# A fused two-layer kernel whose chunk loop is written out, with TensorE's branch on the weights taken once

## The chip, the cores and the metric

The kernel runs on one core of one Trainium2 chip. The metric is the time on the device, in microseconds (us), as the median of several executions of one launch. A profile is one further execution recorded by the hardware profiler; its own time stands beside its span in the table below.

The core has five engines that each run their own instruction stream and meet only at semaphores: TensorE (PE, with the weight loads shown apart as PEld), VectorE (DVE), ScalarE (ACT), GpSimd (POOL) and SyncE (SP), which here only issues DMAs.

## The reference

The input x is 64 batches x 64 channels x 512 features. All other inputs are weights and two lists of indices.

```python
# layer 0: a 64x64 mix of the channels, chosen per batch, then a gated FFN with ternary weights
y = einsum('bct,bcd->bdt', x, mix_w[idx0])
g = (y @ gate_w.T) * gate_s ; u = (y @ up_w.T) * up_s          # 512 -> 1408
x = x + ((silu(g) * u) @ down_w.T) * down_s                    # 1408 -> 512
# layer 1: a linear layer with a low-rank adapter chosen per batch, then a quantised linear layer
h = x @ W.T + scale[idx1] * ((x @ A[idx1].T) @ B[idx1].T)
s = max(amax(|h|, per token), eps) / 127
x = x + (clip(round(h / s)) * s) @ ternary(weight).T + bias
```

The FFN weights are ternary numbers in float32. The kernel splits the activations in a high and a low part, held as the type F32R, and multiplies both. It tests at run time whether the FFN weights have low bits. If they have none, TensorE reads its operands as F32R (the exact branch); otherwise it takes the other branch, whose products read the same tiles as float32. With this case's inputs the exact branch is the one that runs.

## The kernel before

The tokens (64 batches x 64 channels = 4096) are cut into 8 chunks of 512 (CHUNKS = 8, TOK = 512). The FFN's inner width of 1408 is cut into 11 tiles of 128 (TILES = 11). Everything of a chunk stays on chip; the weights are loaded once, during chunk 0, through three staging buffers, tested, and kept in `ffn0`.

Each engine's stream has the same shape:

1. Chunk 0 of the FFN, written out. On TensorE it runs over seven groups of tiles, (0), (1), (2), (3), (4, 5), (6, 7), (8, 9, 10). For each group TensorE waits for its flag, loads it to a register (`low_bits`) and branches: `with pe.If(low_bits == 0): tiles(True)`, `with pe.Else(): tiles(False)`. The code of both branches lies in the program one behind the other. The last group also holds the mix of chunk 1 (`mix()`) and the last two down products.
2. The loop `Fori(1, CHUNKS - 1)`, a hardware loop over the chunks 1 to 6 with the number of the chunk in a register. Each pass works on the FFN of chunk c and, between its tiles, on layer 1 of chunk c - 1. On TensorE the body again holds a branch with `chunk(c, False, True)` and `chunk(c, False, False)` behind it (lines 687 to 691 of the old file).
3. The last chunk, `chunk(CHUNKS - 1, True, exact)`, written out once, with a branch of its own on TensorE.
4. A tail, written out: layer 1 of the last chunk, in blocks of 128 tokens (lines 698 and following on TensorE).

The order of the work on TensorE is written out by hand. In one chunk it is: gate and up products of tile i (`gate`, `up`: 16 products of 128x512), the down products of tile i - 2 (`down`: 8 products), and in between, ahead of tile 3, the adapter and linear products of the chunk before (`adapter_down`, `h_base`, `h_adapt`), and ahead of tile 7 its quantised products (`ffn_tile`). The last three steps of a chunk are the mix of the next chunk (line 441, 128 products of 64x64), and the down products of tiles 9 and 10, 16 products of 128x512. Then the next chunk begins with gate(0), which waits for `y_lo_done`: ScalarE and VectorE have by then to split the result of the mix into `y_hi` and `y_lo` (lines 794 and 901).

VectorE does in each pass: `x1` and `x1_low` of the chunk before, then for each tile `hidden` (line 910) and `hid_low` (line 916), with the masking, the maximum, the scaling, the quantising and the results of the chunk before in between, and `y_low` of the next chunk at the end. Ahead of the loop it makes once the mask and the constants (`make_mask`, lines 1060 to 1080). ScalarE does the silu (line 800), the high parts (lines 809, 822, 794) and the copies of h (line 813). GpSimd does one reduction over the partitions per chunk.

SyncE's stream has all large loads. Ahead of its loop it issues, among others, `load_mix(1)`, the writing back of the split adapters (`keep_split`) and then `load_own(0)`: for each of 8 batches one load into `a_own` (line 337) and two into `b_own` (lines 342 and 344). `adapter_down` of chunk 0, which TensorE runs in the first pass of the loop, waits for all 8 of `a_own`. In its loop `steady(c, False)` loads rows and mix weights of chunk c + 1, the adapters of chunk c, stores the output of chunk c - 1 and loads the columns of chunk c.

Semaphores only count up. In the loop the value waited for is computed from the register of c; outside of it it is a literal.

Line numbers of the profile are those of the kernel that it was taken of. Line 476 is the product inside `split_products`, which all gate, up and down products share, told apart by the tile they write: `banks` for gate and up, `accs` for down.

Of the kernel before, what the change touches and what calls it, by code (L numbers as in the profile page):

```python
# [40 lines left out]
def adaln_ffn_kernel(nc, x_rows, x_cols, mix_idx, adapter_idx, mix_w, ffn0_w, vectors,  # L41
# [3 lines left out]
    TILES = ffn0_w.shape[1]  # L45
    KD = D // P
# [3 lines left out]
    CHUNKS = BATCHES // NB  # L50
# [28 lines left out]
    with ExitStack() as ctx:  # L79
# [3 lines left out]
        def sem(name):  # L83
            return ctx.enter_context(nc.semaphore(name))
# [159 lines left out]
        w_lo_done = sem("w_lo_done")  # L244
# [63 lines left out]
        def _(sp):  # L308
# [102 lines left out]
            def steady(c, last):  # L411
                if not last:
                    sp.wait_ge(mix_done, (c + 1) * KD)
                    load_mix(c + 1)
                sp.wait_ge(h_done, c * KD)
                load_own(c)
                store(c - 1)
                for m in range(KD):
                    sp.wait_ge(stored[m], c * 16)
                    load_cols(c, m)  # L420

            with sp.Fori(1, CHUNKS - 1) as c:
                steady(c, False)
            steady(CHUNKS - 1, True)
            c = CHUNKS - 1
# [9 lines left out]
        def _(pe):  # L435
# [20 lines left out]
            def mix_ready(c):  # L456
                pe.wait_ge(xr_in, c * 16)
                for pair in range(PAIRS):
                    pe.wait_ge(mixw_in[pair], (c + 1) * 2 * 16)
                pe.wait_ge(silu_done, c * TILES)  # L460
                pe.wait_ge(hid_done, c * TILES)
# [9 lines left out]
            def split_products(psum, lhs, hi, lo, exact, first, last):  # L471

                n = len(lhs)
                for k in range(n):
                    for part in (hi[k], lo[k]):
                        mm = pe.matmul(psum, lhs[k][exact], part if exact else part.bitcast(F32),  # L476
                                       start=first and k == 0 and part is hi[k],
                                       stop=last and k == n - 1 and part is lo[k])
                return mm

            def weight(i, which, k):

                w = ffn0[:, i, which, k * P:(k + 1) * P]
                return w.bitcast(F32), w
# [11 lines left out]
            def first_gate_up(exact):  # L496

                for ready, ys, done in ((y_hi_done, ys_hi, False), (y_lo_done, ys_lo, True)):
                    for n, k in enumerate(Y_ORDER):
                        pe.wait_ge(ready, n + 1)  # L500
                        for which, finished in ((0, gate_done), (1, up_done)):
                            mm = pe.matmul(bank[which][:], weight(0, which, k)[exact],
                                           ys[k] if exact else ys[k].bitcast(F32),
                                           start=(n == 0 and not done), stop=(n == KD - 1 and done))
                            if n == KD - 1 and done:
                                mm.then_inc(finished, 1)

            def up(i, b, exact):
                split_products(bank[b][:], [weight(i, 1, k) for k in range(KD)], ys_hi, ys_lo, exact,
                               True, True).then_inc(up_done, 1)  # L510

            def down(c, i, exact, mix_behind=False):

                pe.wait_ge(hid_lo_done, c * TILES + i + 1)
                for m in range(KD):
                    if mix_behind and m == KD - 1:
                        mix_ready(c + 1)
                    mm = split_products(acc[m][:], [weight(i, 2, m)], [hid_hi[:, i % (LAG + 1), :]],
                                        [hid_lo[:, i % (LAG + 1), :]], exact, i == 0, i == TILES - 1)
                    if i == TILES - 1:  # L520
                        mm.then_inc(acc_done, 1)
                if i < TILES - 1:
                    mm.then_inc(down_tile, 1)
# [133 lines left out]
            for group in GROUPS:  # L657
                i0, i1 = group[0], group[-1]
                pe.wait_ge(flag_done, i1 + 1)
                pe.wait_ge(tile_kept, i1 + 1)  # L660
                low_bits = pe.value_load(flags[0:1, i1:i1 + 1].bitcast(I32))

                def tiles(exact):
                    for i in group:
                        if i > 1:
                            pe.wait_ge(hid_done, i - 1)
                        if not exact:
                            pe.wait_ge(raw_in[i], 16)
                        if i == 0:
                            first_gate_up(exact)  # L670
                        else:
                            a, b = gate(i, exact)
                            up(i, b, exact)
                        if i >= LAG:
                            down(0, i - LAG, exact, i == TILES - 1)
                    if i1 == TILES - 1:
                        mix()
                        for i in range(TILES - LAG, TILES):
                            down(0, i, exact)
                with pe.If(low_bits == 0):  # L680
                    tiles(True)
                with pe.Else():
                    tiles(False)

            pe.wait_ge(w_lo_done, KD + 2)
            with pe.Fori(1, CHUNKS - 1) as c:
                with pe.If(low_bits == 0):
                    chunk(c, False, True)
                with pe.Else():
                    chunk(c, False, False)  # L690
            with pe.If(low_bits == 0):
                chunk(CHUNKS - 1, True, True)
            with pe.Else():
                chunk(CHUNKS - 1, True, False)

            c = CHUNKS - 1

# [87 lines left out]
        def _(act):  # L787
# [76 lines left out]
                    for k in (2 * (i - 7), 2 * (i - 7) + 1):  # L864
                        act.activation(w_hi[:, k, :], w_stage[:, k, :], ACT.Copy).then_inc(w_hi_done, 1)
            y_high(1, banks)
            with act.Fori(1, CHUNKS - 1) as c:
                chunk(c, False)
            chunk(CHUNKS - 1, True)
            x1_high(CHUNKS - 1)  # L870
# [26 lines left out]
        def _(dve):  # L897
# [225 lines left out]
            y_low(1, banks)  # L1123
            make_mask()

            with dve.Fori(1, CHUNKS - 1) as c:
                chunk(c, False)
            chunk(CHUNKS - 1, True)
            c = CHUNKS - 1
# [26 lines left out]
        @block.gpsimd  # L1156
        def _(pool):
            def max_all(n, toks):
                pool.wait_ge(wsum_all, 1)
                pool.wait_ge(amax_done, n + 1)  # L1160
                pool.partition_all_reduce(amax_all[:, toks], amax[:, toks], P, RMAX).then_inc(amax_all_done, 1)  # L1161

            pool.memset(silu_warm[:], 0.0).then_inc(warm_zero, 1)
            pool.memset(pe_warm, 0.0).then_inc(warm_zero, 1)
            pool.memset(reduce_warm[:], 0.0).then_inc(reduce_ready, 1)
            pool.dma_start(vecs[:], vectors).then_inc(small_in, 16)
            pool.dma_start(ad_i[:], adapter_idx.rearrange("(a b) -> a b", a=1).broadcast_to([P, BATCHES])
                          ).then_inc(small_in, 16)
            pool.dma_start(scal[:], scalings.rearrange("(a b) -> a b", a=1).broadcast_to([P, P // RANK])
                          ).then_inc(small_in, 16)  # L1170
            pool.wait_ge(reduce_ready, 1)
            pool.partition_all_reduce(reduce_warm[:], reduce_warm[:], P, RMAX).then_inc(reduce_ready, 1)
            for i in range(TILES):
                pool.wait_ge(tested, i + 1)
                pool.partition_all_reduce(flags[:, i:i + 1], inexact_to[:, i:i + 1], P, RMAX).then_inc(flag_done, 1)
            pool.wait_ge(wsum_done, 1)
            pool.partition_all_reduce(wsum[:, 1:2], wsum[:, 0:1], P, RADD).then_inc(wsum_all, 1)
            pool.iota(part_i[:, 0:1], pattern=[[0, 1]], base=0, channel_multiplier=1).then_inc(iota_done, 1)
            pool.iota(nums_i[:], pattern=[[1, P // RANK]], base=0, channel_multiplier=0).then_inc(iota_done, 1)
            pool.iota(slot_i[:], pattern=[[0, BATCHES // HALF], [1, HALF]], base=0, channel_multiplier=0  # L1180
                      ).then_inc(iota_done, 1)
            pool.iota(ident_i[:], pattern=[[1, P]], base=0, channel_multiplier=-1).then_inc(iota_done, 1)

            pool.wait_ge(reduce_ready, 2)
            pool.partition_all_reduce(reduce_warm[:], reduce_warm[:], P, RMAX).then_inc(reduce_ready, 1)
            with pool.Fori(1, CHUNKS - 1) as c:
                max_all(c - 1, slice(0, TOK))
            max_all(CHUNKS - 2, slice(0, TOK))

# [47 lines left out]
```

## Time and profile before

| | before |
|---|---|
| median of 3 runs | 669.19 us (669.14 to 669.85) |
| the profiled execution | 669.39 us |
| its span, first to last instruction | 667.6 us |
| mean granted TensorE clock | 0.997 |
| TensorE busy | 652.6 us, 98% |
| VectorE busy | 371.3 us, 56% |
| ScalarE busy | 206.1 us, 31% |
| mean DMA rate | 78 GB/s |

The time of an execution is a little more than its span (669.39 against 667.6), since it takes in the start and end of the program. A busy share alone says only which engine has the most work. What an engine waits for, and which chain of work ends last, stands in the chain of waits; a stretch of it called "issue" is time in which the engine waited for nothing that the profile shows, neither data nor a semaphore.

The profile also lists DMA queues. Besides the queues that move data there are two whose kind is "instruction": they move the program itself, piece by piece, from memory to the engines.

### The profile page before, as it was taken

The page shows a single profiled execution, that of the slowest core. Times are in us where ns is not written, and L with a number is a line of the kernel's source. Part 1 is how long each engine was busy: PE and PEld are TensorE (multiplying, and loading weights), DVE is VectorE, ACT ScalarE, POOL GpSimd, SP SyncE. Part 2 cuts the span into 40 slices and gives each one's busy share as a digit, 9 for nine tenths or more (in the row PEclk, how much of TensorE's full clock was granted, in tenths as well). Part 3 has the DMA queues.
Part 4 walks back from the last instruction along what each step waited for, and adds up shares of the span by engine and source line. Part 5 has one row for each costly group of instructions (what it writes and reads, how often), then busy time and mean ns, then how long its engine had stood idle before and what let it go on. Part 6 is the DMA issues. An engine that isn't in the chain of part 4 may idle for free.

```text
span 667.6 us, 11216 instructions
## 1 busy us (share of the span) xinstructions
PE 652.6 (98%) x3973; PEld 531.9 (80%) x3980; DVE 371.3 (56%) x483; ACT 206.1 (31%) x319; POOL 21.1 (3%) x35
## 2 busy tenths in 40 slices
PE   6999999999999999999999999999999999999996
PEld 4788788787887888878888788887888788887884
DVE  3877745836268261772618545285544746258366
ACT  3663331224221252212422124221422124221251
POOL 2100001000010000100001000000001000010000
PEclk8999999999999999999999999999999999999999
DMA  7684532422034220440205411153102430034202
GB/s 259 217 321 155 85 99 38 90 95 73 1 48 96 75 71 0 66 131 23 71 1 77 141 35 35 16 78 126 66 5 31 63 126 1 0 49 86 88 2 64
DMA packets 94415, 51.86 MB, mean 78 GB/s; under 512 B 75282, under 2 KB 78370, under 8 KB 94130
## 3 DMA queue, kind: packets, MB, share of 16 engines
q1 hardware_dynamic: 93826, 50.55, 29.5%
q10 hardware_dynamic: 464, 0.85, 0.4%
q8 instruction: 21, 0.34, 0.2%
q0 software_dynamic: 96, 0.05, 0.1%
q14 instruction: 8, 0.07, 0.0%
HBM read 41.73 MB, written 9.70 MB: 77 GB/s over the span
## 4 chain that ended last, share of the span: by engine, by line
PE 95%; DVE 1%; SPq 1%; issue 1%; DMA 1%; ACT 0%; POOL 0%; DVEq 0%; ACTq 0%
PE banks L476 47%; PE accs L476 24%; PE banks L527 4%; PE banks L528 4%; PE banks L529 4%; PE banks L567 4%; PE banks L441 2%; PE banks L539 2%; PE banks L559 1%; PE banks L558 1%; PE banks L707 1%; PE accs L707 0%; DMA mixw<-mix_w 0%; SPq L289 0%; DVE y_lo L901 0%
## 5 line engine op out<-in xcount | busy, mean ns | idle before, releaser
L476 PE MATMUL banks<-y_hi,ffn 128*128 128x512 f32 x696 | 272.6, 392 | 2.5 <-issue 1.8
L476 PE MATMUL banks<-y_lo,ffn 128*128 128x512 f32 x696 | 271.0, 389 | 0.0
L476 PEld LDWEIGHTS banks<-y_hi,ffn 128*128 128x128 f32 x696 | 130.7, 188 | 31.2 <-issue 3.7
L476 PEld LDWEIGHTS banks<-y_lo,ffn 128*128 128x128 f32 x696 | 130.7, 188 | 26.9
L476 PE MATMUL accs<-hid_hi,ffn 128*128 128x512 f32 x352 | 137.8, 392 | 0.0
L476 PE MATMUL accs<-hid_lo,ffn 128*128 128x512 f32 x352 | 137.0, 389 | 0.0
L910 DVE SCALAR_TENSOR_TENSOR hid<-banks,vecs,gated 128x512 f32<-128x512 f32 x88 | 65.1, 740 | 92.8 <-PE banks L476 92.7
L809 ACT ACTIVATE hid_hi<-hid 128x512 fp32r<-128x512 f32 x88 | 55.6, 632 | 182.2 <-DVE hid L910 161.2
L800 ACT ACTIVATE gated<-banks,vecs 128x512 f32<-128x512 f32 x88 | 60.5, 687 | 132.4 <-PE banks L476 132.1
L916 DVE TENSOR_TENSOR hid_lo<-hid,hid_hi 128x512 fp32r<-128x512 f32 x88 | 60.9, 692 | 66.8 <-ACT hid_hi L809 66.8
L476 PEld LDWEIGHTS accs<-hid_hi,ffn 128*128 128x128 f32 x352 | 66.1, 188 | 14.1
L476 PEld LDWEIGHTS accs<-hid_lo,ffn 128*128 128x128 f32 x352 | 66.1, 188 | 13.5
L955 DVE TENSOR_REDUCE per_token<-h 128x512 f32<-128x2048 f32 x7 | 26.6, 3804 | 79.2 <-ACT h L813 79.2
L527 PE MATMUL banks<-x_hi,w_hi 128*128 128x512 f32 x112 | 43.8, 391 | 0.0
L528 PE MATMUL banks<-x_lo,w_hi 128*128 128x512 f32 x112 | 43.8, 391 | 0.0
L529 PE MATMUL banks<-x_hi,w_lo 128*128 128x512 f32 x112 | 43.6, 389 | 0.0
L813 ACT ACTIVATE h<-banks 128x512 f32<-128x512 f32 x28 | 16.0, 596 | 64.4 <-PE banks L559 64.4
L1161 POOL PARTITION_ALL_REDUCE per_token<-per_token x7 | 12.5, 1788 | 515.7 <-DVE per_token L955 515.7
L822 ACT ACTIVATE x_hi<-xc 128x512 fp32r<-128x512 f32 x32 | 20.2, 633 | 18.0 <-DVE xc L935 17.5
L901 DVE TENSOR_TENSOR y_lo<-banks,y_hi 128x512 fp32r<-128x512 f32 x28 | 18.7, 689 | 12.1 <-ACT y_hi L794 11.2
L529 PEld LDWEIGHTS banks<-x_hi,w_lo 128*128 128x128 f32 x112 | 21.0, 188 | 4.5
L567 PE MATMUL banks<-q,qw 128*128 128x512 bf16 x105 | 23.8, 379 | 0.5
(138 smaller groups left out, 525.3 us busy)
## 6 DMA issues: line engine op xcount, KB each, us to landing
xc<-x_cols SPq DMA_DIRECT2D x32, 256.0 KB, 3.6
b_own<-b_split SPq DMA_DIRECT2D x128, 64.0 KB, 2.3
out<-xc SPq DMA_DIRECT2D x32, 256.0 KB, 2.1
xr<-x_rows SPq DMA_DIRECT2D x7, 1024.0 KB, 5.4
a_own<-a_split SPq DMA_DIRECT2D x64, 64.0 KB, 2.4
xc<-ffn_w SPq DMA_DIRECT2D x4, 768.0 KB, 4.2
w_stage<-ffn_w SPq DMA_DIRECT2D x3, 768.0 KB, 5.5
h<-ffn_w SPq DMA_DIRECT2D x3, 768.0 KB, 4.7
```

The source lines that it names most:

```text
L476: mm = pe.matmul(psum, lhs[k][exact], part if exact else part.bitcast(F32), start=first and k == 0 and part is hi[k], stop=last and k == n ...
L527: pe.matmul(psum, whi, hi, start=first, stop=False)
L528: pe.matmul(psum, whi, lo, start=False, stop=False)
L529: return pe.matmul(psum, wlo, hi, start=False, stop=last)
L567: mm = pe.matmul(psum, qw[:, k, m * P:(m + 1) * P], q[:, k, toks], start=(k == 0), stop=(k == KD - 1))
L800: act.activation(gated[:, i % 2, :], bank[2 * (i % 2)][:], ACT.Silu, scale=gs[:, i:i + 1]).then_inc(silu_done, 1)
L809: act.activation(hid_hi[:, i % (LAG + 1), :], hid[:, i % 2, :], ACT.Copy).then_inc(hid_hi_done, 1)
L822: act.activation(x1_hi[:, m, :], xc[:, m, :], ACT.Copy).then_inc(x1_hi_done, 1)
L901: dve.tensor_tensor(by_batch(y_lo[:, t, :]), y_psum(psum, t), by_batch(y_hi[:, t, :].bitcast(F32)), ALU.subtract).then_inc(y_lo_done, 1)
L910: dve.scalar_tensor_tensor(out=hid[:, i % 2, :], in0=bank[2 * (i % 2) + 1][:], scalar=us[:, i:i + 1], in1=gated[:, i % 2, :], op0=ALU.mult ...
L916: dve.tensor_tensor(hid_lo[:, i % (LAG + 1), :], hid[:, i % 2, :], hid_hi[:, i % (LAG + 1), :].bitcast(F32), ALU.subtract).then_inc(hid_lo ...
L955: dve.tensor_reduce(amax[:, toks], h[:, :, toks].rearrange("p m n -> p n m"), AX.X, ALU.max, apply_absolute_value=True).then_inc(amax_done, 1)
```

## The change

The hardware loops over the chunks 1 to 6 on all five engines become loops of the Python program, so each pass is written out with a literal c. On TensorE the branch on `low_bits` is taken once behind chunk 0's sixth group: the function `rest(exact)` holds the tiles of the group and, for the last group, all later chunks too. Both of its versions stand in the program, one behind the other, and the tail stands behind them.

```diff
# SyncE
-            with sp.Fori(1, CHUNKS - 1) as c:
+            for c in range(1, CHUNKS - 1):
                 steady(c, False)
# TensorE, inside "for group in GROUPS"
+                def rest(exact):
+
+                    tiles(exact)
+                    if i1 == TILES - 1:
+                        pe.wait_ge(w_lo_done, KD + 2)
+                        for c in range(1, CHUNKS - 1):
+                            chunk(c, False, exact)
+                        chunk(CHUNKS - 1, True, exact)
+
                 with pe.If(low_bits == 0):
-                    tiles(True)
+                    rest(True)
                 with pe.Else():
-                    tiles(False)
-
-            pe.wait_ge(w_lo_done, KD + 2)
-            with pe.Fori(1, CHUNKS - 1) as c:
-                with pe.If(low_bits == 0):
-                    chunk(c, False, True)
-                with pe.Else():
-                    chunk(c, False, False)
-            with pe.If(low_bits == 0):
-                chunk(CHUNKS - 1, True, True)
-            with pe.Else():
-                chunk(CHUNKS - 1, True, False)
+                    rest(False)
# ScalarE (and VectorE the same)
-            with act.Fori(1, CHUNKS - 1) as c:
+            for c in range(1, CHUNKS - 1):
                 chunk(c, False)
# GpSimd
-            with pool.Fori(1, CHUNKS - 1) as c:
+            for c in range(1, CHUNKS - 1):
                 max_all(c - 1, slice(0, TOK))
```

Nothing is moved in the order of the work: each engine runs the same compute instructions and the same DMAs in the same order, and each wait has the same value.

## Rows read from the trace of the kernel before

**Rows 1.** The page: busy time, and the chain that ended last by engine.
```profile
PE 652.6 (98%) x3973; PEld 531.9 (80%) x3980; DVE 371.3 (56%) x483; ACT 206.1 (31%) x319; POOL 21.1 (3%) x35
PE 95%; DVE 1%; SPq 1%; issue 1%; DMA 1%; ACT 0%; POOL 0%; DVEq 0%; ACTq 0%
```

**Rows 2.** Windows, each from the start of one mix (line 441) to the next.
```profile
core 0: us, PE busy (x) PEld busy (x) DVE busy (x) ACT busy (x) POOL busy (x), PEclk, DMA share, GB/s
70.97:152.83 81.86, 80.63 (x489) 65.70 (x489) 46.01 (x67) 22.46 (x36) 1.81 (x1) 1.00 0.37 78
152.83:234.19 81.36, 80.61 (x489) 65.69 (x489) 42.88 (x54) 22.79 (x36) 1.78 (x1) 1.00 0.26 60
234.19:314.57 80.38, 80.31 (x488) 65.77 (x488) 42.78 (x54) 22.69 (x36) 1.78 (x1) 1.00 0.25 60
...
475.35:555.73 80.38, 80.31 (x488) 65.75 (x488) 42.77 (x54) 22.69 (x36) 1.78 (x1) 1.00 0.25 60
```

**Rows 3.** Chain of waits (start us, us, what) at the ends of chunks 0, 1, 2, 6.
```profile
71.04 2.02 PE banks L441 x128
73.07 3.85 PE accs L476 x16
76.92 1.16 issue
...
152.90 2.02 PE banks L441 x128
154.92 3.85 PE accs L476 x16
158.78 0.68 issue
...
234.25 2.02 PE banks L441 x128
236.28 3.86 PE accs L476 x16
240.14 10.88 PE banks L476 x48
...
557.83 3.86 PE accs L476 x16
561.68 10.88 PE banks L476 x48
```

**Rows 4.** DMA queues of 72:79, then 90:152, 152:162, 165:555 (whole), 555:632.
```profile
q8 instruction: 3, 0.05, 4.1%
...
q8 instruction: 2, 0.03, 0.2%
...
q8 instruction: 3, 0.05, 2.2%
...
## 3 DMA queue, kind: packets, MB, share of 16 engines
q1 hardware_dynamic: 54752, 23.11, 25.1%
issues: line engine op xcount, KB each, median us to landing
...
q8 instruction: 3, 0.05, 0.2%
q14 instruction: 3, 0.02, 0.1%
```

**Rows 5.** Windows: PE from chunk 3's first product to its mix, and chunk 7's.
```profile
240.00:314.57 74.57, 74.50 (x344) 60.68 (x343) 38.69 (x48) 20.18 (x32) 1.78 (x1) 1.00 0.24 55
561.50:636.00 74.50, 74.43 (x344) 60.88 (x344) 39.29 (x48) 20.23 (x32) 1.78 (x1) 1.00 0.23 50
```

**Rows 6.** Timeline (start us, us, engine line op, [idle before]) of VectorE, then ScalarE, chunk 1.
```profile
74.37 1.50 DVE L901 TENSOR_TENSOR y_lo<-banks,y_hi 128x512 fp32r<-128x512 f32 x2
...
79.25 0.06 DVE L1080 MEMSET rounder<- 128x1 f32 x1
79.68 2.73 DVE L935 SCALAR_TENSOR_TENSOR xc<-accs,vecs,xc 128x512 f32<-128x512 f32 x4 [0.37 <-DVE rounder L1080]
...
84.73 0.74 DVE L910 SCALAR_TENSOR_TENSOR hid<-banks,vecs,gated 128x512 f32<-128x512 f32 x1
...
82.97 0.67 ACT L800 ACTIVATE gated<-banks,vecs 128x512 f32<-128x512 f32 x1
```

**Rows 7.** Timeline of TensorE in chunk 1: gate(2), up(2) and adapter_down begin.
```profile
78.08 0.49 PE L476 MATMUL banks<-y_hi,ffn 128*128 128x512 f32 x1 [1.16 <-issue]
...
85.48 0.39 PE L476 MATMUL banks<-y_hi,ffn 128*128 128x512 f32 x1
...
87.29 0.39 PE L476 MATMUL banks<-y_hi,ffn 128*128 128x512 f32 x1
...
90.92 0.28 PE L539 MATMUL banks<-x_hi,a_own 128*128 128x256 f32 x1
```

**Rows 8.** Timeline of SyncE: the last load into a_own; DMA issues of 86.3:86.9, its landing.
```profile
86.60 0.55 SPq L337 DMA_DIRECT2D a_own<-a_split  x1
...
a_own<-a_split SPq DMA_DIRECT2D x1, 64.0 KB, 2.4
```

More of the change, by code:

```diff
@@ L1124, in _ @@
             make_mask()
-            with dve.Fori(1, CHUNKS - 1) as c:
+            for c in range(1, CHUNKS - 1):
                 chunk(c, False)
@@ L1185, in _ @@
             pool.partition_all_reduce(reduce_warm[:], reduce_warm[:], P, RMAX).then_inc(reduce_ready, 1)
-            with pool.Fori(1, CHUNKS - 1) as c:
+            for c in range(1, CHUNKS - 1):
                 max_all(c - 1, slice(0, TOK))
```

## The prediction

> **What bounds the kernel now.** I read the busy shares first: TensorE is busy for 98% of the span and holds 95% of the chain that ended last [rows 1]. So a change that removes no product can only gain what little of the span TensorE spends not multiplying, and everything that the change saves on the other engines (register arithmetic, separate waits) is beside the path unless it makes TensorE start earlier. The 1% of the chain that is called "issue" is therefore the first thing to look for: TensorE idle with no data missing.
>
> The second view is one that cuts the span at a mark that comes once per chunk. I took the start of the mix, since it has the same work behind it and ahead of it each time. From the third window on a chunk lasts 80.38 us, and TensorE is busy for 80.31 of them [rows 2]. The windows from 234.19 to 555.73 are four and agree within 0.01 us. The first two are longer with the same number of products: 81.86 and 81.36 us. So the excess over the steady chunk is 81.86 - 80.38 = 1.48 us in the first and 81.36 - 80.38 = 0.98 us in the second, 2.46 us in all. The clock is 1.00 in all of them, so it is not the clock.
>
> The third view says where in the window it lies: in the chain of waits, right behind the 16 down products that close chunk 0 there are 1.16 us of "issue", and 0.68 us at the same place of chunk 1; at the ends of chunks 2 and 6 the gate products follow the down products at once [rows 3]. The remaining 0.3 us of each excess is the modelled end of a product, 0.39 us long although one starts every 0.23, and the slower first products after an idle stretch (the first one after it took 0.49) [rows 7].
>
> The fourth view says what these two places have and the others lack. The queue of kind "instruction" q8 moved 3 packets around the first gap and 3 around the second, and in the 390 us of the window 165:555, with four and a half chunks, the list of queues has no instruction queue at all [rows 4]. Program is thus fetched when it runs for the first time, and once the loop's code has been through a full turn nothing is fetched again. I infer from this that q8 is TensorE's and that both gaps are the time in which its sequencer waited for code behind a jump: from the end of the exact branch over the other branch's code to the loop (chunk 0 to 1), and over it to the loop's end and back to its head (chunk 1 to 2). The later turns jump the same way, find the code present, and lose nothing.
>
> **The change part by part.**
>
> The loop and the branches on TensorE. Behind the change, chunk 1 stands directly behind the last down product of chunk 0, in the same branch, and chunk 2 directly behind chunk 1. Both jumps are gone. That takes away 1.48 + 0.98 = 2.46 us. The four later back-edges inside the loop cost nothing now [rows 3], so taking them away gives nothing. The Trainium skill, in "Runtime: NRT & Kernel Launch", section Instruction fetch mechanics, says that a taken branch whose target lies outside the current two pages forces a fetch before execution goes on. By that rule every turn would stall; taking the smaller stall for the turns from chunk 2 to 6, the sum would be 4 x 0.98 = 3.9 us more, and the time 662.8. The trace disagrees for those turns: no instruction packet and no idle time.
>
> The price of code that runs once. After the change chunks 2 to 6 are code that TensorE has not run before, and so must be fetched on the way. What does that cost? There are three stretches of such code in the trace. In chunk 1, from 90 to 152, 2 packets of q8 came in [rows 4]; the window that holds this chunk has 81.86 - 80.63 = 1.23 us without a product [rows 2], of which the gap at the chunk's start takes 1.16 [rows 3], so that 0.07 is left for all the rest, as in a steady window. Chunk 7 is written out and runs once: 3 packets of q8 and 3 of q14 came in [rows 4], and its 344 products took 74.43 us of busy time in a window of 74.50, against 74.50 in 74.57 for chunk 3, which came from the loop [rows 5]. The hardest stretch is the mix: 128 weight loads and 128 products in 2.02 us, the fastest reading of program in the kernel. The mixes of chunks 0 and 1 ran from code on its first pass and took 2.02 us, as that of chunk 2 did from kept code [rows 3]. So I take nothing for sequential fetching; its bounds are 0 and, if each of the 5 chunks that become fresh code lost what the cheaper of the two gaps cost, 5 x 0.98 = 4.9 us. I take 0 since the nearest rows are the mixes themselves.
>
> Literals in place of registers. On TensorE this takes some register instructions out of each chunk; chunk 7, which has literals already, is as long as chunk 3 [rows 5], so it is worth 0 (bounds: 0.07 us per chunk either way, the difference of these two windows, 0.4 us for six chunks). On VectorE, ScalarE and GpSimd it lies beside 98% of TensorE. On SyncE it makes the issue of DMAs at most quicker, and no load of the steady loop is waited for.
>
> What is late next in chunk 1. TensorE starts chunk 1 some 1.48 us earlier, the other engines don't: VectorE is at its masks until 79.31 (79.25 + 0.06), and only then begins `x1` [rows 6]. Each wait of TensorE must have that much to spare. Gate(0): `y_lo` is done at 74.37 + 1.50 = 75.87, and TensorE would begin at 78.08 - 1.48 = 76.60: 0.7 to spare. Gate(2), which needs the first silu: 82.97 + 0.67 = 83.64 against 85.48 - 1.48 = 84.00: 0.36 to spare. Up(2), which needs the first `hid`: 84.73 + 0.74 = 85.47 against 87.29 - 1.48 = 85.81: 0.34 [rows 6, 7]. Both grow by up to 0.37 us, VectorE's pause between the last constant and `x1`, where its loop is entered and now isn't [rows 6]. `adapter_down`: the last load of `a_own` is issued at 86.60 and lands 2.4 later, at 89.0, against 90.92 - 1.48 = 89.44: 0.44 to spare [rows 7, 8]. These loads are issued ahead of SyncE's loop and don't move. So nothing is given back on paper, but three margins of about 0.4 us are thin. If one falls short by the time of a hand-over, a few tenths return; the most that can return there is the 1.48 of the first gap.
>
> Chunk 2 keeps the pattern of the steady chunks, which have no gap, so its 0.98 is safe. The tail keeps its code, its jump over the other branch (longer, but one jump as before) and its waits.
>
> The sum against the profiled execution is 669.39 - 2.46 = 666.93 us. That execution is 0.20 above the median of the runs, so against the median it is 669.19 - 2.46 = 666.73. I name 666.8, with a tenth given back on the thin margins.
>
> **The rivals.**
>
> Late inputs in chunk 1. The stall of TensorE's sequencer has hidden how late VectorE's and SyncE's work is. For it: the three margins of 0.34 to 0.44 us, and that `a_own` comes in by DMAs whose landing time varies. Against it: VectorE gains up to 0.37 itself. If 0.5 to 1.0 us return, the time is 667.2 to 667.7.
>
> Only the back-edge goes. If the 1.48 us behind chunk 0 are not the jump but something that stays in front of chunk 1 (the wait for the split weights, the hand-over from the mix), only the second excess goes: 669.19 - 0.98 = 668.2. For it: this gap is longer than the other and the wait on `w_lo_done` stands in it. Against it: q8's 3 packets just there, and the same hand-over without a gap at four later boundaries.
>
> Slower: TensorE runs out of code at each chunk boundary. The mix eats program at some fourteen times the usual pace (256 instructions in 2.02 us, against 48 products with their weight loads, 96 instructions, in 10.88 us), and only 3.85 us of down products lie behind it as cover [rows 3]. Both gaps stand right there. Before, chunks 2 to 6 had their code at hand; now all five have to fetch theirs at this place. With a stall of 0.98 us at each, 4.9 come and 2.46 go: 669.19 - 2.46 + 4.9 = 671.6. It decides the sign from 2.46 / 5 = 0.5 us per boundary on. For it: the packets of q8 are seen at the two gaps, and neither boundary that loses nothing fetched any. Chunk 7 has no mix and says nothing on this. Against it: the mixes themselves didn't slow down on fresh code, and a jump explains the gaps without it. In a sentence apart: the same page of the Trainium skill says that the sequencer fetches the next page while it executes the current one, and that crossing a page is mostly hidden; by that this rival falls, and the trace agrees inside chunks 1 and 7, but has no fresh boundary without a jump but the one from the loop into chunk 7.
>
> **How the numbers follow.** Both gaps go and little returns: 0.64, 666.8, own range 666.4 to 667.2. Late inputs: 0.12, 667.2 to 667.7. Only the back-edge: 0.12, 668.2. Slower, by fetching: 0.12, around 671.6, and less where the stall is smaller. The kernel's runs are told from no change by 0.2%, 1.34 us. So faster takes the first two, 0.76, with a hundredth or two lost at the edge: 0.75. Same is the third and the weak end of the fourth: 0.14. Slower is the rest: 0.11. The range begins at 665.9, for some tenths gained at places that I put at zero (the literals' 0.4 and a luckier tail), and goes to 668.8, which takes in the third case; what is left out is the slower case and a little at the lower end.
>
> **What would show it.** In the profile after, the windows from mix to mix should all be 80.4 us, the first up to 0.5 longer; the "issue" pieces behind the down products of chunks 0 and 1 should be gone from the chain; q8 should show some 20 packets more, spread over the span, some four per chunk, with no idle time beside them. A gap of 0.5 us or more ahead of the gate products of chunks 2 to 6 would show the slower rival; an idle stretch at `adapter_down`, gate(2) or up(2) of chunk 1 the first; a remaining 1.2 us ahead of chunk 1 the second. The prediction is wrong if the windows 3 to 6 are not 80.38 any more, in either direction, or if the first window doesn't fall.

## The result and the profile after

The changed kernel takes 668.08 us (median of 13 runs, 667.44 to 669.32), the kernel before 669.71 us in 13 runs beside them. The ratio is 0.9977, with a 95% interval of 0.9969 to 0.9986. That is 0.9 to 2.1 us less, 1.6 at the median; 2.46 were forecast, and 1.34 us is the bound of 0.2% that the prediction names. The interval reaches to both sides of that bound: that the kernel is faster is shown, that it is faster by 0.2% is not. A second series of the same kernel gave 0.9972 (0.9962 to 0.9982).

The profiled execution took 667.65 us (before: 669.39), its span is 665.9 (667.6), the mean granted clock 1.0 (0.997). The windows of the changed kernel, each again from the start of one mix to the next, answer to [rows 2]. The columns are the same:

```profile
core 0: us, PE busy (x) PEld busy (x) DVE busy (x) ACT busy (x) POOL busy (x), PEclk, DMA share, GB/s
70.49:150.88 80.39, 80.39 (x489) 65.76 (x488) 46.09 (x67) 22.47 (x36) 1.81 (x1) 1.00 0.39 78
150.88:231.27 80.39, 80.39 (x489) 65.76 (x488) 42.81 (x54) 22.69 (x36) 1.78 (x1) 1.00 0.27 61
...
472.43:552.82 80.39, 80.39 (x489) 65.78 (x488) 42.81 (x54) 22.68 (x36) 1.78 (x1) 1.00 0.27 61
```

All six windows are 80.38 or 80.39 us. The 81.86 and 81.36 of the first two are gone, and TensorE is busy in them from end to end. So 1.47 + 0.97 = 2.44 us went where they were expected to go. The page shows that the program came in piece by piece, 37 packets of q8 where it was 21, and 19 of q14 where it was 8:

```profile
q8 instruction: 37, 0.61, 0.4%
q14 instruction: 19, 0.16, 0.1%
```

Why is the span then only 1.7 us shorter? The chain of waits of the changed kernel (start us, us, what) has one new piece behind the last chunk, in the tail, where lines 698 and 703 are the old 702 and 707:

```profile
636.91 0.23 PE banks L698 x2
...
638.30 0.23 PE banks L698 x2
638.53 0.23 PE banks L703
638.77 1.09 issue
639.86 0.39 PE banks L703
```

Eleven products into the tail TensorE stops for 1.09 us with no data missing. In the kernel before, the same products ran without a stop: its chain goes on from the last down products to the tail in pieces of 0.23 to 0.47:

```profile
639.82 0.29 PE banks L702 x2
640.10 0.47 PE banks L707 x2
640.57 0.23 PE banks L702 x2
640.80 0.47 PE banks L707 x2
```

From the start of the last down product to the start of TensorE's last product it is 23.55 us before and 24.75 after, 1.20 more. The balance of the two profiled executions is thus 2.44 gained in the chunks, 1.20 lost in the tail, and 0.47 gained at the start (the first mix ahead of the loop begins at 70.49 against 70.97), 1.71 in all, which is the difference of the spans. The 0.47 are not put down to the change: the start scatters by up to 1 us from one execution to the next, as the last figures of the part on the prediction show. By these two traces the change itself is worth 2.44 - 1.20 = 1.24 us, inside the measured interval.

### The profile page after: what moved, and what is told of

Its sections match the earlier page's. It is cut to its first block, busy times and chain, and to the rows that moved or that the text cites. A ratio compares the mean times of both kernels' runs of the same rounds, so it can differ in the third digit from the quotient of the medians.

```text
span 665.9 us, 10512 instructions
## 1 busy us (share of the span) xinstructions
PE 652.7 (98%) x3980; PEld 531.0 (80%) x3980; DVE 371.3 (56%) x483; ACT 205.9 (31%) x319; POOL 21.4 (3%) x35
## 4 chain that ended last, share of the span: by engine, by line
PE 96%; DVE 1%; SPq 1%; issue 1%; DMA 0%; ACT 0%; POOL 0%; DVEq 0%; ACTq 0%
PE banks L476 47%; PE accs L476 24%; PE banks L527 4%; PE banks L528 4%; PE banks L529 4%; PE banks L567 4%; PE banks L441 2%; PE banks L539 2%; PE banks L559 1%; PE banks L558 1%; PE banks L703 1%; PE accs L703 0%; SPq L289 0%; DVE y_lo L897 0%; DMA mixw<-mix_w 0%
## 5 line engine op out<-in xcount | busy, mean ns | idle before, releaser
L567 PE MATMUL banks<-q,qw 128*128 128x512 bf16 x112 | 25.4, 380 | 0.0
```

The source lines that it names most:

```text
L567: mm = pe.matmul(psum, qw[:, k, m * P:(m + 1) * P], q[:, k, toks], start=(k == 0), stop=(k == KD - 1))
```

## The experiments

Theory: every stop of TensorE here is a wait for its own program behind a jump, at a place not yet fetched; the change takes away two such stops and makes one. The rivals: the two stops were hand-overs of data, or the loop instructions themselves; the new stop is a wait for data; the other engines' loops carry part of the effect. The four kernels that were run first in several executions have the kernel before beside them at 669.45 us (25 runs), the last four at 669.48 (22 runs). Of the kernels that were run once, only what their traces show is used, since single times scatter by as much as the effect.

**The tail without a jump ahead of it.** The lines of the tail become a function; only its call is shown.

```diff
                         chunk(CHUNKS - 1, True, exact)
+                        tail()     # TensorE's whole tail, in both versions of the branch
```

> The changed kernel with the tail (layer 1 of the last chunk) moved inside both versions of TensorE's branch, so that no jump stands between the last chunk and the tail; the jump now comes behind the last product. Theory A (the 1.09 us of issue in the tail of the changed kernel is TensorE waiting for code behind the jump over the other version): the stretch from the first tail product to the end shortens by 1.26 us, no issue piece is left there, and the time is 669.4 - 2.46 - 0.1 = about 666.8 to 667.0 us where the kernel before runs at 669.4, ratio 0.996. Theory B (the gap is a wait for something else at that place, such as the stored adapters or the split columns of the last chunk): the gap stays and the time is that of the changed kernel, 667.7 to 668.1, ratio 0.9977.

Measured: 667.1 us (8 runs), ratio 0.9968 (0.9954 to 0.9982). The chain has no stop there:

```profile
632.94 4.76 PE accs L476 x21
637.70 0.23 PE banks L656 x2
637.93 0.47 PE banks L661 x2
638.40 0.23 PE banks L656 x2
```

The stretch from last down product to last product is 23.52 us, 1.23 less than in the changed kernel. The jump now stands at the end of the program, and there 4.9 us pass from the start of the last product to the end of the span where it was 4.6. That third of a microsecond isn't shown to be the jump's: it stands behind VectorE's last instruction (from its start at 662.01 to the end 3.7 us, against 3.4 from 662.44 in the changed kernel), where only the last store of the output is left to wait for. The new stop was the jump's, and theory B is out by the trace; the interval of the times overlaps that of the changed kernel.

**The same jump, landing elsewhere.**

```diff
                 with pe.Else():
+                    if i1 == TILES - 1:
+                        for _ in range(24):     # never run
+                            pe.matmul(bank[0][:], pe_warm[:, 0:P], pe_warm[:], start=True, stop=True)
                     rest(False)
```

> The changed kernel with 24 more products at the head of the version of TensorE's branch that isn't taken. They never run; they only put the tail's code 48 instructions further back. Theory A1 (the tail's gap depends on where in a fetched piece of code the jump lands: eleven products behind the landing TensorE runs over the end of the piece): the gap of 1.09 us is gone, time about 666.8 to 667.0, ratio 0.996. Theory A2 (it depends on how far the jump goes): the jump is longer, the gap stays, ratio 0.9977. Theory B (a wait for data): the gap stays as well.

Measured: 667.05 us (5 runs), ratio 0.9961 (0.9949 to 0.9974). The stop of 1.09 us is gone, and a smaller one stands ahead of the tail's first product:

```profile
631.83 5.21 PE accs L476 x23
637.04 0.27 issue
637.31 0.47 PE banks L701 x2
```

The stretch from last down product to last product is 24.0 us, against 24.75. So the jump is a little longer than in the changed kernel and costs 0.7 us less. Where it lands decides, as A1 says. But the landing itself isn't always free.

**And with less padding**, 10 products in place of 24.

> As the kernel with 24 products of padding, but with 10, so the tail's code lies 20 instructions further back than in the changed kernel, and the jump should land some 8 instructions ahead of the end of a piece. Theory A1 (position in the piece): a gap of 1 us or more at the very start of the tail, ahead of its first products in place of behind the eleventh. Theory A2 (no dependence on the position): the gap stays behind the eleventh product or is gone for another reason.

Measured in a single run: 670.87 us, beside a single 669.83 for the kernel before. The chain:

```profile
632.96 3.85 PE accs L476 x17
636.81 0.19 issue
637.00 0.36 PE banks L701
637.36 2.44 issue
639.80 0.29 PE banks L701
```

The stop moved from behind the eleventh product to behind the first, by the ten products that were inserted, and it is larger by about the time of the ten that no longer run ahead of it. It ends at 639.80, where in the changed kernel it ended at 639.86: TensorE goes on when the next piece of program is there, however few of its products it had left to run till then. This kernel lost more than its stop. The windows right behind show why:

```profile
638.00:641.00 3.00, 1.20 (x7) 1.08 (x7) 2.00 (x4) 0.26 (x1) 0.00 (x0) 1.00 0.03 5
641.00:645.00 4.00, 4.00 (x19) 3.56 (x18) 0.00 (x0) 0.00 (x0) 0.00 (x0) 0.57 0.00 0
```

After the idle stretch the granted clock fell to 0.57 of full speed for 4 us, half of it (1.2 GHz) for nearly all of that time. The tail's TensorE stretch is 28.05 us in this kernel, 4.5 more than without any stop. By 639.92, still at full clock, TensorE is 3.0 us behind the kernel with the tail inside; the other 1.5 come behind it, with the stretch at half clock.

**The change on TensorE alone** (the other four engines keep their loops).

> The change on TensorE alone; VectorE, ScalarE, GpSimd and SyncE keep their loops over the chunks. Theory A (all that the change moves comes from TensorE's own code): the windows from mix to mix are all 80.4 us, the tail's gap of 1.09 us is there as in the changed kernel, time 667.7 to 668.1, ratio 0.9977. Rival (the written-out loops of the other engines carry a part, since chunk 1 needs VectorE and SyncE in time): the first window stays longer than 80.4 by 0.3 to 1 us, ratio 0.998 to 0.999.

Measured: 668.11 us (12 runs), ratio 0.9983 (0.9974 to 0.9991). The first window from mix to mix is 80.39 us, and the tail's stop is there with 1.25 us, and 0.21 ahead of its first product. That first one is new, and the profiled execution also had the clock at half for about its last 6 us (0.58 in the window 660 to 667.2); neither is shown to come from the other engines' loops.

**The change on the other four engines alone.**

> The change on the other four engines alone; TensorE keeps its loop and both its branches. Theory A: the two excesses stay, 1.48 us in the first window from mix to mix and 0.98 in the second, the others are 80.38, no gap in the tail beyond those of the kernel before; time as before, ratio 0.9995 to 1.0005. Rival: 0.3 us or more of the first excess goes, since VectorE enters chunk 1 without its loop's entry, ratio below 0.9995.

Measured: 669.36 us (11 runs), ratio 0.9998 (0.9989 to 1.0007). The two long windows stay:

```profile
71.39:153.60 82.21, 80.69 (x489) 65.67 (x489) 46.16 (x67) 22.53 (x36) 1.81 (x1) 1.00 0.39 77
153.60:235.20 81.60, 80.67 (x489) 65.68 (x489) 42.91 (x54) 22.80 (x36) 1.78 (x1) 1.00 0.26 60
```

TensorE's program is that of the kernel before, and so are its two stops, a little longer (1.82 and 1.21 of excess). By the windows nothing of the gain comes from the other engines; the interval of the times alone would leave room for 0.7 us. The tail in this kernel has no stop (23.52).

**The branch hoisted, the loop kept.**

```diff
-                        for c in range(1, CHUNKS - 1):
+                        with pe.Fori(1, CHUNKS - 1) as c:
                             chunk(c, False, exact)
```

> The changed kernel, but on TensorE the chunks 1 to 6 are a hardware loop again, inside the version of the branch that is taken (no branch in the body). Theory A (each excess is a jump to code that isn't there yet): chunk 1 is entered without a jump, so the first window from mix to mix is 80.4; the first turn back to the loop's head still costs something in the second window, 0.3 to 0.98 us, the later ones nothing; q8 moves about as few packets as before. Rival (the excess behind chunk 0 is the wait for the split weights or the hand-over from the mix): the first window keeps 1 us or more.

Measured in a single run: 666.51 us, beside 669.83. The windows:

```profile
70.50:150.89 80.39, 80.39 (x490) 65.78 (x490) 46.10 (x67) 22.47 (x36) 1.81 (x1) 1.00 0.39 79
150.89:231.28 80.39, 80.39 (x491) 65.78 (x490) 42.81 (x54) 22.69 (x36) 1.78 (x1) 1.00 0.26 61
```

This refutes a part of my own theory. The first turn back to the loop's head costs nothing, not 0.3 us or more. TensorE's queue q8 moved 17 packets, fewer than in the kernel before, and the tail has no stop in this layout (23.62 us). So the loop was not the cost; the jumps over the other version were, both of them.

**The kernel before without the other version in its program.** This kernel leaves out the version for weights with low bits, so it is right only for inputs like this case's.

```diff
                 with pe.Else():
-                    tiles(False)
+                    pe.nop()
...
                 with pe.Else():
-                    chunk(c, False, False)
+                    pe.nop()
...
             with pe.Else():
-                chunk(CHUNKS - 1, True, False)
+                pe.nop()
```

> The kernel before with its loop and branches, but the version for weights with low bits is left out of TensorE's program and a no-op stands in its place, so each jump over it goes a few instructions. Theory A (distance of the jump's target, so fetching): the 1.48 us of the first window go altogether, since the loop lies right behind chunk 0, and of the second window's 0.98 some part stays for the jump back to the head. Rival (the branch and loop instructions themselves cost it): both excesses stay, 1.48 and 0.98.

Measured in a single run: 666.42 us, beside 669.83. Loop, branches and register waits are all still there:

```profile
70.53:150.92 80.39, 80.39 (x490) 65.76 (x490) 45.95 (x67) 22.46 (x36) 1.81 (x1) 1.00 0.36 76
150.92:231.31 80.39, 80.39 (x491) 65.75 (x490) 42.78 (x54) 22.69 (x36) 1.78 (x1) 1.00 0.26 61
...
q8 instruction: 12, 0.20, 0.1%
```

Both excesses are gone although not one branch or loop instruction was taken out. This is the plainest of the runs: the cost belonged to jumps that have to go over code that isn't run, not to the branches as such. Whether length or landing place decides, this run alone doesn't tell; the padded kernels do.

**A loop of two chunks per turn**, inside the taken version.

```diff
-                        for c in range(1, CHUNKS - 1):
-                            chunk(c, False, exact)
+                        with pe.Fori(0, (CHUNKS - 2) // 2) as t:
+                            chunk(t * 2 + 1, False, exact)
+                            chunk(t * 2 + 2, False, exact)
```

> The changed kernel with TensorE's chunks 1 to 6 as a loop of three turns with two chunks in each, inside the taken version. It asks how much code TensorE keeps. Each chunk is about 1010 instructions, so a body is about 2020. If that much is kept: q8 moves nothing in the third turn and there is no gap at its start. If not: q8 moves packets in each turn, and both turns back cost 0.5 to 1.5 us each; a loop body of this size would be worse than writing the chunks out.

Measured in a single run: 670.08 us, beside 669.83. The code isn't kept: from 390 to 552, the third turn's stretch, q8 moved 9 packets, where the loop with one chunk per turn has no line of q8 from 165 to 560. The chain at the first turn back, and at the second:

```profile
231.47 2.00 PE banks L441 x123
233.47 0.67 issue
234.15 0.34 PE banks L441 x5
234.48 3.87 PE accs L476 x16
238.35 0.66 issue
239.02 6.18 PE banks L476 x26
...
394.19 2.00 PE banks L441 x123
396.20 0.44 issue
396.64 0.34 PE banks L441 x5
396.98 3.89 PE accs L476 x16
400.87 7.25 PE banks L476 x32
```

The first turn back costs 0.66 us, the second nothing, where I had expected 0.5 to 1.5 of each. What I had not expected is the other stop, in the middle of the mix, behind its 123rd product, where the code runs straight on. It comes again in the mixes that begin at 394.19 and 555.76, each time with 5 products left. It shows that straight code can run dry too. The queue's rows say when: a packet of q8 moved in 231.3 to 231.7, as the mix began, and 246 instructions later (123 products and their weight loads), at 233.47, TensorE was through what it had.

**The kernel before, padded in the same way.**

> The kernel before, with 24 products of padding at the head of chunk 0's last version for weights with low bits. They never run; they put the loop and all behind it 48 instructions further back. Theory A1 (what a jump costs depends on where in a fetched piece of code it lands): the excess of the first window changes from 1.48 us to 0.5 or less, the second's 0.98 changes too, in either direction, and the time falls by 1 to 2.4 us without any change to what runs. Theory A2 (only that the target is far and not yet fetched): both excesses stay within 0.1 us and the time is that of the kernel before.

Measured: 669.89 us (10 runs), ratio 1.0006 (0.9996 to 1.0015). The windows:

```profile
70.62:153.59 82.97, 80.87 (x489) 65.69 (x489) 46.01 (x67) 22.57 (x36) 1.81 (x1) 1.00 0.38 76
153.59:234.66 81.07, 80.66 (x489) 65.68 (x488) 42.86 (x54) 22.80 (x36) 1.78 (x1) 1.00 0.26 60
```

The excess of the first window rose from 1.48 to 2.58 us, that of the second fell from 0.98 to 0.68. Both moved, as A1 says, but the time didn't fall as I had written for it: the gain of the second was outweighed by the first. The chain at the first boundary has now two stops, 1.14 us ahead of the first product and 0.97 us ahead of the tenth:

```profile
76.57 1.14 issue
77.71 2.33 PE banks L476 x9
80.04 0.97 issue
```

The second has the pattern of the changed kernel's tail. I read the one as the wait for the piece that the jump lands in, and the other as that for the next one, whose packet starts at 78.58.

**The two best forms and the changed kernel, side by side.**

> The hoisted branch with TensorE's hardware loop inside it once more, timed. Its windows from mix to mix were all 80.39 and its tail had no gap, so it should be 1.2 us faster than the changed kernel run beside it (the tail's gap), ratio to the kernel before 0.9955 to 0.9965. If the single earlier time was luck of the run's start, it lies at 0.997 or above.

> The hoisted branch with TensorE's hardware loop and the tail both inside the version that is taken, so that no jump over the other version is left ahead of the last product. Theory A: no excess in any window and no gap at the tail's start, tail from the last down product to the last product 23.5 us, time as the kernel with the hoisted loop within 0.2 us, ratio 0.9955 to 0.9965. Rival: the loop's first turn back lands badly in this layout and costs 0.5 to 1.5 us in the second window.

> The changed kernel once more, beside the two others. All theories: the gap of 1.09 us of issue behind the eleventh product of the tail is in this profile too, since the program is the same and its layout with it; ratio to the kernel before 0.9970 to 0.9980.

Measured:

| | median us | ratio | 95% | start to first mix | last down to last product |
|---|---|---|---|---|---|
| hoisted loop (6 runs) | 667.5 | 0.9963 | 0.9949 to 0.9978 | 70.78 | 24.21 |
| hoisted loop, tail inside (8) | 667.45 | 0.9972 | 0.9960 to 0.9984 | 70.62 | 23.51 |
| changed kernel again (9) | 667.78 | 0.9972 | 0.9962 to 0.9982 | 70.55 | 24.83 |

The two last columns are of the profiled execution. The changed kernel has its stop again, 1.13 us behind the eleventh product, and neither of the other two has one. But the timed runs don't separate the three: their intervals overlap. The expected advantage of 1.2 us over the changed kernel isn't shown by these medians; 0.3 us is what they differ by. In the profile of the hoisted loop the clock is 0.89 in the window 640 to 665, so half speed took part of what the missing stop gave; in the earlier profile of the very same program it was 1.00 from 640 to 664, and the stretch 23.62 us. The lowest medians of the complete kernels that were run more than once are those of the padded kernel (667.05) and of the tail inside (667.1), in another series, with the intervals 0.9949 to 0.9974 and 0.9954 to 0.9982. The changed kernel, both forms of the hoisted loop, the tail inside and the 24 products of padding all beat the kernel before, and by their traces those without a stop in the tail beat the changed kernel too; by the measured times that last step is not settled.

## Why the prediction was right, and where it wasn't

The measured 668.08 is inside the range of 665.9 to 668.8, and 1.3 us above the named 666.8. Of these, 0.5 us are the kernel before itself, whose median is 669.71 here and was 669.19 in the runs that the sum started from; 0.8 are the gain that was missing, 1.63 in place of 2.46. The forecast of faster held, at two thirds of its size. Step by step:

The bound was right: TensorE is the whole path, and the two long windows were the only thing to win. They measured 2.44 us against 2.46 forecast. The step "fetching of straight code costs nothing" held for this layout: 16 more packets of q8 (some 20 were forecast) and six windows without an idle moment. Literals in place of registers are worth 0, as taken: on TensorE the windows of the hoisted loop, with registers, and of the written-out one are 80.39 both, and the change on the other engines alone gave 0.9998. The late inputs of chunk 1 didn't come: the first window is 80.39, so all three thin margins held.

The step that failed is the one sentence on the tail, that it "keeps its code, its jump over the other branch (longer, but one jump as before) and its waits", and costs no more. This term was set at 0 and measured 1.20 us. I had seen that such a jump cost 1.48 and 0.98 us at two places and nothing at a third, and took the third for safe since its instructions stayed the same. But what stays the same is the instruction, not the place that it lands at. The padded kernels show it: with identical work and one jump, the TensorE stretch of the tail is 24.0, 24.75 or 28.05 us (the last with 3.4 us at half clock in it), where only the position of the landing was changed. The rows of before had a hint. In [rows 4] there are three packets around each gap, so a jump asks for more than one piece. The trace says how late the piece behind the landing is: into the tail of the changed kernel one packet of q8 starts at 633.97 and the next at 637.59; in the kernel before they start at 636.90 and 640.11. That is 3.6 and 3.2 us later, but in the kernel before TensorE did not run out of the first piece before the second had come, as its unbroken chain shows.

Half of my reading of the second excess was wrong: I had put it to the jump "over it to the loop's end and back to its head". The way back is free: the hoisted loop, whose first turn back is as fresh as that of the kernel before, lost nothing there. It was the jump over the other version. That didn't change the sum, because the change takes away both. It would have changed advice: writing the loop out was not needed, hoisting the branch was enough.

The slower rival, running dry at the mix, did not happen in the changed kernel, but its mechanism is real. The kernel with two chunks per turn shows it with 0.67 and 0.44 us at the mix, in straight code. My argument against it, that the mixes of chunks 0 and 1 had run at full pace on fresh code, was only good for the positions that the pieces had there. Which mix meets the start of a piece was not in the prediction's reckoning, so that none stopped in the changed kernel is luck. It was near: its packet of q8 starts at 231.57, 0.30 us into the mix of 231.27; in the kernel with two chunks per turn it starts 0.06 us into the mix, and that one ran dry with 5 products left.

The "only the back-edge goes" rival is out by the first window. In the kernel with the hoisted loop, whose body came in by four to five packets of q8 in its first pass, four turns back left the window 165 to 560 without a packet of q8 and without a stop. The Trainium skill, in "Runtime: NRT & Kernel Launch", section Instruction fetch mechanics, has the rule that a taken branch out of the current window of two pages forces a fetch. For these turns back the measurement says otherwise; for a jump to code that hasn't run, the rule agrees with the stops seen here.

The remaining half microsecond of the profiled difference is the start. In the first 20 us the granted clock (the third number from the end) was 1.00 in the changed kernel's execution and 0.83 in that of the kernel with the tail inside:

```profile
0.00:20.00 20.00, 14.76 (x166) 8.61 (x167) 8.95 (x11) 8.75 (x11) 4.11 (x14) 1.00 0.78 255
```

```profile
0.00:20.00 20.00, 14.80 (x163) 10.21 (x164) 8.63 (x11) 8.79 (x10) 4.11 (x14) 0.83 0.74 251
```

The first mix ahead of the loop began at 70.49 in the one and at 71.30 in the other, with the same program up to that place. Over all profiles it lies between 70.4 and 71.4. It isn't a function of the clock alone: one execution with the clock at half for as long as that one began it at 70.62. This scatter of up to 1 us is as large as the effects that were looked for. So single times rank these kernels badly, while the windows from mark to mark agree within 0.01 us.

## What to carry to other kernels

When an engine with no slack has a branch with a large version that isn't taken, take the branch once, or leave the version out where it can't be needed; putting it where no taken path has to jump over it should do the same, but was not run. And a hardware loop whose body is small enough to be kept costs nothing here and saves fetches, so it need not be written out (a body of one chunk and some 1010 instructions was kept, one of two chunks was not). After any change that moves code, look for "issue" pieces in the chain of waits just behind the jumps that stayed, since their cost changes with the layout: what a change gains by removing one jump, it can lose at another that it doesn't touch. And measure effects as small as this one, 0.2%, by windows between two marks of the trace, since start and clock move the whole time by as much.

## What the runs showed of the hardware that was not expected

Where TensorE ran out of program in the middle of straight code, 2.3 to 2.6 us passed from the start of the packet to the next instruction, though the packet itself took 0.9 to 1.4 us: in the changed kernel a packet of q8 falls in 637.4 to 637.8 and TensorE goes on at 639.86, with 10 products of padding it falls in 637.2 to 637.6 and TensorE goes on at 639.80, and in the loop with two chunks it falls in 231.3 to 231.7 and TensorE goes on at 234.15. (The starts are 637.59, 637.38 and 231.53.) Behind a jump it was more: in the kernel before, the last packet ahead of each stop starts at 74.08 and 155.87, takes 2.0 and 1.5 us, and TensorE goes on at 78.08 and 159.46, 4.0 and 3.6 us after its start. What the longer way is made of stays open.

```profile
q8 instruction: 1, 0.02, 14.5%
```

That is the line of q8 in the 0.4 us window of the changed kernel; 14.5% of 16 engines for 0.4 us are 0.93 us. Behind a jump, two such waits can follow each other, 1.14 and 0.97 us in the padded kernel before, with nine products between them. And a stop of 2.44 us was followed by a fall of the granted clock, to 0.57 in the window 641 to 645, so that the stop cost more than its own length; that is one trace, and stops of 1.09 to 1.25 us at this place had no such fall right behind them.

Two things stay open. The jump into the tail costs 0.2 to 0.3 us at its landing in some kernels and nothing in others, and the layout alone is not the reason: the kernel with the change on TensorE alone has the changed kernel's program there, and a stop that the other lacks. Its packet of q8 started 1.99 us ahead of the last down product, and 2.55 in the changed kernel; why it was later wasn't tried. And how much code exactly TensorE keeps wasn't measured; it lies between the two loops that were run.
